# Leaving out the filler products of TensorE in an audio tower kernel

## What was changed

The helper that issues the fillers, its three calls (18, 4 and 32 products) and the three constants are removed. Nothing else is changed: all waits stay in their places.

```diff
--- before.py
+++ after.py
@@ -69,9 +69,6 @@
 DVE_AHEAD = {"start": 1, "norm": 2, "clip0": 1, "scan0": 1, "clip1": 1, "scan1": 2, "first": 2, "pair0": 2,
              "pair1": 0, "pair2": 3, "pair3": 4, "project": 6}
 
-WARM_NORM = 18
-WARM_GATES = 4
-WARM_FFN = 32
 
 B2 = slice(0, D)
 BV = slice(D, D + INNER)
@@ -1015,11 +1012,6 @@
                                               start=(t == GT - 1), stop=(t == GT - 2), tile_position=(0, s * B))
                 mm.then_inc(used, 1)
 
-            def keep_clock(n):
-
-                for _ in range(n):
-                    nc.tensor.matmul(bank[7][:], ones_bf[:], restart[:, 0:HTOK], start=True, stop=True)
-
             pe.wait_ge(x_in, 32)
             for n in range(NCH):
                 if n == 5:
@@ -1059,13 +1051,10 @@
                     ranks(0)
                     pe.wait_ge(h1T_done, half)
                     pe.wait_ge(att_done, att_count(HP))
-                    keep_clock(WARM_NORM)
                 for u in range(NU):
                     pe.wait_ge(xn_done, half * NU + u + 1)
                     mm = nc.tensor.transpose(bank[1][:, u * P:(u + 1) * P], xn[:, u, :], ident[:])
                 mm.then_inc(xnT_ps, 1)
-                if half:
-                    keep_clock(WARM_GATES)
                 after("norm")
                 pe.wait_ge(xnT_done, half + 1)
                 pe.wait_ge(wa_in, 16)
@@ -1211,7 +1200,6 @@
 
             ranks(1)
 
-            keep_clock(WARM_FFN)
 
             def transpose_rows(j):
                 pe.wait_ge(sx_done, j + 1)
```

## What the kernel has to compute

```python
h = einsum('bg,egp->bep', x, weight * mask) + bias        # x 64x5000, weight 16x5000x128
h = h + attention(layernorm(h))   # rms norm; sigmoid gates, clipped, cumulative product over tokens;
                                  # 8 heads of 64, causal sim without softmax, projection to 128
h = h + experts(layernorm(h))     # argmax over 8 experts, 128 -> 512 -> gelu -> 128, times max probability
```

## The kernel as it stood

| what | value |
|---|---|
| time, median of 3 runs (lowest, highest) | 250.9 us (246.63, 251.55) |
| time of the profiled execution, and its span | 250.61 us, 248.9 us |
| mean granted clock of TensorE | 0.957 |
| busy: TensorE, VectorE, ScalarE, GpSimd | 195.3, 181.0, 65.5, 44.1 us |
| the fillers (L1021), 52 of them in the trace | 13.3 us busy, first at 151.8 us, last at 205.2 us |
| TensorE busy in 218 to 230 us (expert tiles) | 12.00 us |
| end of the chain of waits, by engine | PE 33%, DMA 20%, issue 19%, DVE 18% |

### Its profile

One profiled execution on the slowest core, in us unless ns is written; L12 is line 12 of the kernel. 1 busy time (PEld: TensorE's weight loads), 2 busy tenths in 40 slices (PEclk: granted clock), 3 DMA queues, 4 the chain that ended last, 5 costly groups with the idle time before them and its releaser, 6 DMA issues.

```text
span 248.9 us, 3871 instructions
## 1 busy us (share of the span) xinstructions
PE 195.3 (78%) x1426; PEld 97.7 (39%) x1428; DVE 181.0 (73%) x301; ACT 65.5 (26%) x137; POOL 44.1 (18%) x72
## 2 busy tenths in 40 slices
PE   0383953788765999989499989898797596999990
PEld 0010210222212432334346433433486345999980
DVE  0359699999888699995999966568862776666630
ACT  0200000000001573422100000497731304666640
POOL 7600000200003100200000012134000340355442
PEclk9999799999997799999799999999999899999996
DMA  7999999999999629999759899991000013320000
GB/s 182 397 368 415 424 421 420 342 363 388 409 392 423 252 55 374 347 251 396 309 180 354 284 271 216 371 402 57 0 5 0 3 43 68 80 59 12 16 25 0
DMA packets 18587, 58.34 MB, mean 234 GB/s; under 512 B 2710, under 2 KB 11088, under 8 KB 13320
## 3 DMA queue, kind: packets, MB, share of 16 engines
q1 hardware_dynamic: 16048, 54.58, 61.0%
q0 software_dynamic: 1376, 3.17, 4.4%
q10 hardware_dynamic: 1144, 0.35, 0.7%
HBM read 52.47 MB, written 5.02 MB: 231 GB/s over the span
## 4 chain that ended last, share of the span: by engine, by line
PE 33%; DMA 20%; issue 19%; DVE 18%; POOL 5%; SPq 1%; ACT 1%; DVEq 1%; POOLq 0%; ACTq 0%
DMA ring<-in_w_main 14%; PE bank L1013 10%; DVE ring L684 8%; PE bank L1243 6%; PE bank L1230 6%; DMA ring<-in_w_rest 3%; DMA xT<-in_x_t 3%; PE bank L1074 2%; POOL sorted_rows L493 2%; PE bank L1084 2%; PE bank L1158 2%; PE bank L1172 1%; DVE stats L688 1%; PE bank L1112 1%; PE bank L1241 1%
## 5 line engine op out<-in xcount | busy, mean ns | idle before, releaser
L1013 PE MATMUL bank<-ring,xT 128*64 128x512 f32 (+1 forms) x320 | 81.4, 640 | 29.0 <-DVE ring L684 17.4
L684 DVE TENSOR_TENSOR ring<-ring,maskt 128x2048 f32<-128x2048 f32 x38 | 85.9, 2286 | 13.5 <-DMA ring<-in_w_main 13.2
L1013 PEld LDWEIGHTS bank<-ring,xT 128*64 128x64 f32 (+1 forms) x320 | 21.9, 144 | 80.5 <-DVE ring L684 35.7
L549 ACT ACTIVATE xnT<-bank,gamma_sb 128x512 f32<-128x512 f32 x2 | 2.4, 1184 | 75.5 <-PE bank L1065 75.5
L524 POOL DMA_INDIRECT out_tower<-ginv,dest x15 | 16.0, 1068 | 25.5 <-DVE dest L983 13.9
L650 ACT ACTIVATE cum<-bank,att 128x128 f32<-128x128 f32 x60 | 17.1, 369 | 8.4 <-PE bank L1230 8.4
L1230 PE MATMUL bank<-gl,att 128*128 128x128 f32 x120 | 16.1, 277 | 0.6 <-ACT gl L640 0.6
L1230 PEld LDWEIGHTS bank<-gl,att 128*128 128x128 f32 x120 | 14.6, 192 | 1.1 <-ACT gl L640 1.1
L518 POOL TENSOR_TENSOR scale<-tiny,pow_half 128x4 f32<-128x4 f32 x2 | 2.1, 1035 | 67.3 <-DVE tiny L901 67.3
L1021 PE MATMUL bank<-restart,ones_bf 128*128 128x512 bf16 x52 | 13.3, 416 | 0.2
L981 DVE SCALAR_TENSOR_TENSOR ginv<-bank,ks 128x128 f32<-128x128 f32 x15 | 5.3, 351 | 9.4 <-PE bank L1243 9.3
(11 more groups left out here) (167 smaller groups left out, 246.5 us busy)
## 6 DMA issues: line engine op xcount, KB each, us to landing
ring<-in_w_main SPq DMA_DIRECT2D x38, 1024.0 KB, 8.9
sorted_rows<-zero_row SPq DMA_DIRECT2D x1, 2904.0 KB, 19.0
ring<-in_w1b SPq DMA_DIRECT2D x1, 2064.0 KB, 13.3
ring<-in_w SPq DMA_DIRECT2D x1, 2048.0 KB, 17.8
maskt<-in_m_main SPq DMA_DIRECT2D x3, 512.0 KB, 13.9
xT<-in_x_t SPq DMA_DIRECT2D x1, 1248.0 KB
ring<-in_w_main SPq DMA_DIRECT2D x2, 512.0 KB
vv_both<-vv POOLq DMA_DIRECT2D x2, 512.0 KB, 8.0
```

The costliest lines, as they stand in the source:

```text
L684: nc.vector.tensor_tensor(v, v, m, ALU.mult).then_inc(masked, 1)
L1013: mm = nc.tensor.matmul(sums(half)[s * B:(s + 1) * B, :], xT[0:k, t, :], v[0:k, i, s * NU:(s + 1) * NU, :], start=(t == GT - 1), stop=(t = ...
```

## Timing with the edit

Run time went up by 2.9%.

| | before | after |
|---|---|---|
| time, median of 5 runs (lowest, highest) | 249.48 us (246.63, 251.55) | 256.49 us (253.42, 258.02) |
| ratio, 95% interval | | 1.0291 [1.0223, 1.0359] |
| profiled execution, span | 250.61, 248.9 us | 253.42, 251.7 us |
| mean granted clock in it | 0.957 | 0.922 |
| TensorE busy | 195.3 us | 187.0 us |

Without the fillers TensorE is busy 8.3 us less, and the kernel takes 7.0 us more.

A forecast was written before the change was run, and what follows sets the result against it. The prediction took TensorE to bound the expert tiles and to be busy nearly all of 158 to 172 us, so lost clock costs time: 250.9 + 2.0 (gates stage) + 2.6 (tiles) = 255.5 us, range 250.5 to 259 in 8 of 10 cases.

The forecast's parts named there:

- The fillers hold the clock through both pauses, and without them it falls in each.: Both TensorE pauses, ahead of the second half's gates and the expert tiles: fillers keep the clock up; removal lets it fall.
- Taking the fillers out saves no time, since TensorE is waiting there.: Both pauses: TensorE waits for other engines, so removal shortens nothing, gaining at most a few tenths of a microsecond.
- The gates, keys and queries lose 2.25 us, 2.0 after waits.: Second half's gates, keys, queries: 9.50 us as in the unfilled first half, against 7.25; plus 2.0 after later waits.
- The tiles lose half of 4 to 7 us of low clock, 2.6 us after small waits.: Expert tiles' start: low clock for 4 to 7 us loses 2.0 to 3.5, say 2.8; 2.6 in the sum.
- The other side: Both stages' starts: VectorE's scan and weight copies set the pace, low clock hides; 251 us or slightly below; no separate chance.

## Afterwards

### Why the prediction was right in its direction, and which term was too small

The main cause is TensorE's clock. In both kernels it falls from 2.4 to 1.2 GHz before TensorE's pause ahead of the expert tiles has begun. The 32 fillers in that pause bring it back; without them nothing does, and the tiles, which are bound by TensorE, run their first 10.1 us at 1.2 GHz: their stage takes 38.07 us instead of 33.91. That is 4.16 of the 6.69 us which the changed kernel loses behind the streaming of the weights. With only the 32 fillers ahead of the tiles put back, the stage took 33.92 us; with only the other 22 put back, 38.09 us. Of the two pauses this is the dearer one.

- *The fillers hold the clock through both pauses, and without them it falls in each.* Right for the first pause: there the granted clock stayed at 1.00 with the fillers and fell at 151.1 us without. Wrong for the second: it fell with the fillers too, at 196.9 us, and without them at 192.1 us, 3.5 us ahead of the pause. What the 32 fillers do is to bring it back, at 200.3 us.
- *Taking the fillers out saves no time, since TensorE is waiting there.* Right. From the end of the last mask to the gates the time was 11.15 us with fillers and 11.29 without; the first transpose of the tiles was released by VectorE in both kernels.
- *The gates, keys and queries lose 2.25 us, 2.0 after waits.* Right, a little large. The stage went from 7.25 to 8.89 us, and to 9.35 and 9.41 us in two other kernels that let the clock fall in the same pause. The loss is half of the time at the low clock within the stage: 3.3, 4.3 and 4.4 us at a granted clock of 0.50 against 1.64, 2.10 and 2.16 us lost. Nothing of it was swallowed behind the stage. The first half's stage, which has no fillers in either kernel and had served as the measure, gave a loss of the right kind; its size is not fixed, for in the trace of the changed kernel the same stage took 8.74 us (79.43 to 88.17), not 9.50, so 1.5 us over 7.25 and not 2.25.
- *The tiles lose half of 4 to 7 us of low clock, 2.6 us after small waits.* This term was mis-sized: 4.16 us. The 4 to 7 us were carried over from the first half's pause, behind which the clock was low for 4.8 us of the gates' stage; the tiles spent 10.1 us at a granted clock of 0.50. The same was seen with the other 22 fillers kept (10.2 us) and with 16 of the 32 kept (10.1 us, up to 219.6), while with 54 fillers of 8 columns the low stretch was 4.6 us and the loss 1.66. "Half of the low stretch, less 0.6 to 0.9 us of waits" fits all four; what was wrong is the length. Why it was 10 us three times and 4.6 once is open. It was not an idle engine: in the changed kernel TensorE was busy for 9.14 of 9.29 us in 206.67 to 215.96, at 0.50. The short waits with which the tiles begin (0.37 and 0.15 us) are the same in all four.
- *Between the values and the tiles the sum had no term.* 0.77 us came from there. In the changed kernel the clock had fallen by 192.1 us, inside the routing products, which took 1.61 instead of 1.06 us; from there to the first tile it took 0.40 us more. The other 0.37 us lie in the attention: the scores of the last pair of heads took 1.60 us instead of 1.22, at a granted clock of 1.00, with a gap in which TensorE waited for nothing that the profile shows. Where only the 32 fillers ahead of the tiles were put back, the same products had a gap of 0.34 us. What makes it is not shown.
- *The other side: the low clock hides in VectorE's waits, 251 us.* It did not hide. TensorE was busy in all of 213 to 230 us in both kernels, so VectorE did not set the pace of the tiles; and the loss of the gates' stage arrived in full at the values.

The total was forecast as 4.6 us over 250.9 us; 7.0 us over 249.48 was measured. The gap of 2.4 us is in the main the tiles (1.6) and the stage between (0.8). That the time itself, 256.49 us, came within 1.0 us of the 255.5 forecast is partly luck: the median of the kernel before came out 1.4 us lower than the one it was added to. The likeliest class named, within 2%, did not come (0.52); slower by over 2% did (0.45).

That it is the fillers' work and not the presence of 54 instructions is shown by the kernel with 54 fillers of 8 columns: same stream, TensorE idle for 9.33 us ahead of the tiles, granted clock 0.50 at both stages' starts, and 4.04 us lost. That the loss follows the clock is seen product by product: the same eight products took 2.07 us at 0.50 and 1.16 at 1.00.

The Trainium skill, "TensorE: Matmul & The Clock Gate", section "What's actually happening", describes two states of the clock, 1.2 GHz after idleness and 2.4 GHz after sustained activity. The traces agree: windows of 1 us show 0.50 or 1.00, except those in which the clock changed. The same section puts the cost of the ramp at under 1% of a typical kernel. Here the low clock of the tiles alone costs 4.16 us of 249.48, 1.7%, and the measurement decides.

### What to carry to other kernels

A pause of TensorE ahead of a stage that TensorE bounds has a price beyond the waiting: here the stage lost 4.2 us to 10 us of low clock at its start. Products that nobody reads can pay for themselves there, but they had to be wide here and to last until shortly before the stage's first real product: 32 that ended about 1.5 us before it saved 4.2 us, 16 that ended 5 us before it saved nothing in that stage, and with 32 of 8 columns, which left a pause of 9.33 us, the stage still lost 1.66 us. Sixteen that end late were not tried. When one trace of each kernel is compared, count from an event behind the noisy part: the spans here differed by 2.8 us, the stages behind the streaming by 6.7 us.

### What the runs showed of the hardware that was not expected

- The fillers ahead of the tiles did not hold the clock, they brought it back. In the kernel before, the clock stood at 0.50 from 197 to 200 us, while they began to run, and at 1.00 from 201 us on (windows: stretch, length, busy us by engine, PEclk, DMA share, GB/s):

```profile
197.00:198.00 1.00, 0.94 (x3) 0.39 (x3) 0.86 (x6) 0.20 (x1) 0.00 (x0) 0.50 0.06 16
200.00:201.00 1.00, 1.00 (x5) 0.45 (x4) 0.90 (x5) 0.00 (x0) 0.69 (x2) 0.83 0.01 0
```

  With the last 32 alone it was low from 197.1 to 203.9 us, and the tiles still started at 1.00.
- The low stretch of a stage varied from trace to trace: 3.3, 4.3 and 4.4 us of the gates' stage in three traces, 10.1, 10.2, 10.1 and 4.6 us of the tiles in four.
- In 7 runs side by side the unchanged kernel took between 247.54 and 252.99 us. The streaming part is the likely source of much of that, though no trace of these runs shows it: its end moved by 3.89 us between the two profiled executions, with chunks that came late for VectorE.
